# LayerNorm arithmetic of the next supertile emitted one expert later, with its two small column steps moved from VectorE to GpSimd and ScalarE

**Profiler page.** The page is one execution under the profiler, slowest core; times in us unless marked ns, Lnnn a source line. Parts: engine busy times, 40 slices in busy tenths (PEclk is TensorE's granted clock), DMA queues, the critical chain, the costliest instruction groups (busy, mean ns, idle before and its releaser), DMA issues.

```text
span 1302.7 us, 17336 instructions; the slowest of 8 cores (1293.9 to 1302.7 us)
## 1 busy us (share of the span) xinstructions
PE 904.6 (69%) x5698; PEld 551.7 (42%) x5760; DVE 691.0 (53%) x1381; ACT 454.3 (35%) x929; POOL 86.0 (7%) x220
## 2 busy tenths in 40 slices
PE   1222146666656486996996997898799699699874
PEld 0111135555444362652563553455365265265331
DVE  4777755656554534345454473573473463554643
ACT  4444433333332434215405504603612622531102
POOL 0000001111111100000000000000000000000000
PEclk9999997777766698998998999999899899899987
DMA  3333436888877934614653553461471461552570
GB/s 99 111 102 111 143 97 123 199 203 193 205 166 180 204 114 146 204 39 130 194 166 129 178 183 107 156 227 67 159 245 43 170 228 68 169 199 86 194 258 33
DMA packets 37673, 196.25 MB, mean 151 GB/s; under 512 B 5840, under 2 KB 7888, under 8 KB 30416
## 3 DMA queue, kind: packets, MB, share of 16 engines
q0 software_dynamic: 17280, 134.23, 35.6%
q1 hardware_dynamic: 20304, 60.91, 14.9%
HBM read 186.73 MB, written 25.17 MB: 163 GB/s over the span
## 4 chain that ended last, share of the span: by engine, by line
PE 55%; DVE 24%; ACT 6%; issue 6%; DMA 6%; DVEq 1%; SPq 0%; ACTq 0%; POOL 0%; POOLq 0%
PE pb L610 24%; PE pb L501 23%; DMA ebuf<-escr 5%; DVE qwb L271 4%; PE pb L664 4%; DVE sC L267 3%; DVE sC L555 2%; PE pb L277 2%; DVE wvT L292 2%; DVE wkT L292 2%; DVE sD L539 2%; DVE sD L549 2%; ACT sA L348 1%; ACT sA L339 1%; ACT xn_fm L414 1%
## 5 line engine op out<-in xcount | busy, mean ns | idle before, releaser
L610 PE MATMUL pb<-ebuf,xn_fm 128*128 128x512 bf16 x1994 | 463.0, 390 | 101.1 <-DVE moe L626 86.4
L610 PEld LDWEIGHTS pb<-ebuf,xn_fm 128*128 128x128 bf16 x2048 | 202.8, 100 | 354.6 <-issue 135.1
L626 DVE SCALAR_TENSOR_TENSOR moe<-pb,ohb,moe 128x512 bf16<-128x512 f32 x224 | 167.8, 749 | 77.9 <-PE pb L610 63.9
L277 PE MATMUL pb<-identb,qwb 128*128 128x128 bf16 x384 | 48.6, 306 | 212.7 <-DVE qwb L271 212.7
L501 PE MATMUL pb<-xn_fm,wkT 128*128 128x256 bf16 x1024 | 134.4, 300 | 7.0 <-ACT xn_fm L414 7.0
L277 PEld LDWEIGHTS pb<-identb,qwb 128*128 128x128 bf16 x384 | 37.2, 138 | 224.0 <-issue 224.0
L501 PEld LDWEIGHTS pb<-xn_fm,wkT 128*128 128x128 bf16 x1024 | 109.0, 107 | 32.3 <-issue 8.9
L501 PE MATMUL pb<-xn_fm,wvT 128*128 128x256 bf16 x1024 | 114.4, 273 | 2.7 <-DVE sC L523 2.7
L501 PEld LDWEIGHTS pb<-xn_fm,wvT 128*128 128x128 bf16 x1024 | 100.1, 98 | 16.1 <-issue 3.0
L257 ACT ACTIVATE sA<-stageQ 128x1024 f32<-128x1024 f32 x48 | 50.7, 1057 | 99.1 <-DVE sC L267 96.3
L523 DVE SCALAR_TENSOR_TENSOR sC<-sB,pb 128x512 f32<-128x512 f32 x64 | 39.7, 682 | 78.0 <-PE pb L501 78.0
(11 more groups left out here) (101 smaller groups left out, 838.0 us busy)
## 6 DMA issues: line engine op xcount, KB each, us to landing
ebuf<-escr POOLq DMA_DIRECT2D x48, 2048.0 KB, 10.2
ebuf<-ewt POOLq DMA_DIRECT2D x64, 256.0 KB, 15.4
escr<-ebuf POOLq DMA_DIRECT2D x8, 2048.0 KB, 8.4
stageQ<-wk SPq DMA_DIRECT2D x16, 512.0 KB, 3.7
stageQ<-wv SPq DMA_DIRECT2D x16, 512.0 KB, 3.8
xb<-xpre SPq DMA_DIRECT2D x16, 512.0 KB, 10.6
xb<-xmain SPq DMA_DIRECT2D x16, 512.0 KB, 13.5
stageQ<-xmain SPq DMA_DIRECT2D x16, 512.0 KB, 11.8
```

The source lines that it names most:

```text
L277: return [e.matmul(bank[:, i2 * 128:(i2 + 1) * 128], qwbf[:, (4 * q + i2) * 128:(4 * q + i2 + 1) * 128], ident[:], start=True, stop=True) ...
L610: ins.append(e.matmul(bank[:, 0:512], xnf[:, kc * ST + j * 128: kc * ST + (j + 1) * 128], kbuf[:, kc * D + nh * 512: kc * D + nh * 512 + 512],
L626: e.scalar_tensor_tensor(dst, bank[:, 0:512], ohcol, src2, ALU.mult, ALU.add)],
```

**Old kernel.**

| | us |
|---|---|
| time, median of 3 runs (lowest, highest) | 1305.61 (1304.83, 1306.21) |
| the profiled execution's own time | 1304.26 |
| its span on the slowest core, core 4 (all cores) | 1302.7 (1293.9 to 1302.7) |
| busy in the span: TensorE matmul / VectorE / ScalarE / GpSimd | 904.6 / 691.0 / 454.3 / 86.0 |
| stretch 800 to 900 us: matmul / VectorE / ScalarE busy | 85.1 / 51.0 / 36.3 |
| from 500 us on, TensorE's expert matmuls (line 610) waiting for VectorE's `moe` (line 626) | 86.4, in 15 waits, longest 9.8 |
| from 500 us on, the same matmuls waiting for a load of expert weights | 8.0, in 6 waits, longest 3.2 |

**Reference program.**

```python
x = L0_attn_x                       # (4, 4096, 1024) float32
xn = _layernorm(x, axis=-1)         # (x - mean) / sqrt(var + 1e-5)
# recurrent part: bitlinear = matmul with weights rounded to -s, 0, s
r = sigmoid(bitlinear(xn, Wr)); k = bitlinear(xn, Wk); v = bitlinear(xn, Wv)
cum = jnp.cumsum(k * v / clip(scale), axis=1)      # scale = exp(position * log_decay)
s = bitlinear(rmsnorm(r * cum * scale, ln_w), Wo)
# expert part: each token takes one of 8 experts by the largest gate score
expert_out = jnp.einsum('bsh,efh->bsef', xn, expert_w)
g = silu(xn + jnp.einsum('bsef,bse->bsf', expert_out, onehot))
return x + s * g
```

**Change tried.** The LayerNorm arithmetic of the next supertile (`emit_ln_math`) moves from hook 1 to hook 2; its load stays in hook 1. In the main part VectorE no longer makes `acol2` and `nbc`: GpSimd makes `nm` = -sum / D and copies `acol` to `acol2`, ScalarE makes `nbc` = `acol` * `nm`, GpSimd copies it to `nbc3`, and the pass that writes `xn_tm` reads `nbc3` and `acol2`. One step of VectorE (`nvar`) stays.

```diff
@@ emit_ln_math, main part
             else:
-                op("vector", lambda e: [
-                    e.tensor_scalar(acol2[:, 0:NSUB], acol[:, 0:NSUB], 1.0,
+                op("gpsimd", lambda e: [
+                    e.tensor_scalar(nm[:, 0:NSUB], t1c[:, 0:NSUB], -1.0 / D,
                                     None, ALU.mult)],
+                   reads=["t1c"], writes=["nm"])
+                op("gpsimd", lambda e: [
+                    e.tensor_copy(acol2[:, 0:NSUB], acol[:, 0:NSUB])],
                    reads=["acol"], writes=["acol2"])
-                op("vector", lambda e: [
-                    e.scalar_tensor_tensor(nbc[:, 0:NSUB], mcol[:, 0:NSUB], -1.0,
-                                           acol[:, 0:NSUB], ALU.mult, ALU.mult)],
-                   reads=["mcol", "acol"], writes=["nbc"])
+                op("scalar", lambda e: [
+                    e.activation(nbc[:, j:j + 1], acol[:, j:j + 1], AF.Identity,
+                                 scale=nm[:, j:j + 1])
+                    for j in range(NSUB)],
+                   reads=["acol", "nm"], writes=["nbc"])
+                op("gpsimd", lambda e: [
+                    e.tensor_copy(nbc3[:, 0:NSUB], nbc[:, 0:NSUB])],
+                   reads=["nbc"], writes=["nbc3"])
                 op("scalar", lambda e, xs=xs, xnt=xnt: [
                     e.activation(xnt[:, j * D:(j + 1) * D], xs[:, j * D:(j + 1) * D],
-                                 AF.Identity, bias=nbc[:, j:j + 1],
+                                 AF.Identity, bias=nbc3[:, j:j + 1],
                                  scale=acol2[:, j:j + 1])
                     for j in range(NSUB)],
-                    reads=[f"x{pp}", "nbc", "acol2"], writes=[f"xn_tm{pp}"])
+                    reads=[f"x{pp}", "nbc3", "acol2"], writes=[f"xn_tm{pp}"])
@@ hooks
                 if st + 1 < NST:
                     emit_ln_load(st + 1, (st + 1) % 2, xmain_h, prefix=False)
-                    emit_ln_math(st + 1, (st + 1) % 2, xmain_h, prefix=False)
 
             def h2():
                 if st + 1 < NST:
+                    emit_ln_math(st + 1, (st + 1) % 2, xmain_h, prefix=False)
                     emit_scan_ue(st + 1, (st + 1) % 2)
```

More of the change, by code:

```diff
@@ L189, in build_nc @@
         nbc = sb("nbc", [128, 2])
+        nbc3 = sb("nbc3", [128, 2])
+        nm = sb("nm", [128, 2])
         rsv = sb("rsv", [128, 2])
```

**Forecast.** TensorE was taken to be bound by VectorE's order, which waits at `nvar` and `acol2` before evicting expert 1. Seven times 5.0 us is 35 us, plus 2 to 3 us from loads: 1268 us, range 1258 to 1281.

**Outcome.** Change in run time: -0.84%.

The changed kernel takes 1294.08 us (median; before 1305.49 on the same chips). The ratio to before is 0.9916, 95% interval 0.9901 to 0.9932: 0.8% faster, about 11 us. Forecast were 1268 us, 1258 to 1281.

What follows compares the result with a forecast made beforehand.

Steps and rivals of the forecast that it cites:

- The mechanism up to expert 3 of each supertile: VectorE evicts expert 1 before the arithmetic, expert 2 starts 5.6 us earlier, ScalarE's chain then sets expert 3, 5.0 us earlier.
- VectorE stands at LayerNorm's waits while expert 1 lies finished; behind the evictions it doesn't: Seven of eight supertiles: waits at `nvar` and `acol2` delay expert 1's evictions, idling TensorE 9.53 us; moved, expert 2 starts 5.6 us earlier.
- ScalarE's chain then sets expert 3, 5.0 us earlier in each supertile: After `xn_tm` and the exponential, transposes' copies begin at about 820.8 and expert 3 at 824.2 rather than 829.13.
- that the way through GpSimd costs only its hops: Ahead of `xn_tm` in a supertile: two trips to GpSimd put it perhaps 0.6 us later, at 816.3.
- the way to the other side: Slow GpSimd steps make transposes and next load slip 6 us beyond the 5 won per supertile: about 1312 us; slower: 0.03.
- whether or not expert 2 begins at the low clock: The 5.0 us won per supertile hold at either clock in expert 2, since ScalarE's chain ends last.
- 2 to 3 us from fewer waits for other loads of expert weights: The load for expert 4 also starts earlier, which may take back 2 to 3 of 8.0 us of load waits.

**Why the prediction was wrong.**

Forecast were 1268 us, 37 less than before; 11 were measured. The mechanism up to expert 3 of each supertile was right, and two costs were missing: a late start of the first supertile, and a low TensorE clock in experts 3 and 4.

- **VectorE stands at LayerNorm's waits while expert 1 lies finished; behind the evictions it doesn't: right.** TensorE's wait ahead of expert 2 fell from a median of 9.5 us to 2.3 (56 supertiles), and what ended it was the load of the expert weights in 33 of them, as forecast. The forecast had the load land 10.2 us after its start; in the supertile shown it was there after 8.5.
- **ScalarE's chain then sets expert 3, 5.0 us earlier in each supertile: right, a little small.** From the end of expert 1 to the start of expert 3 the median fell from 22.9 to 16.9 us, 6.0 less, 42 us over seven supertiles. The changed kernel's `nvar` isn't held up (1.35 us of wait), and the two trips to GpSimd put `xn_tm` about 0.7 us later (0.6 estimated).
- **The step that failed first: that the way through GpSimd costs only its hops.** That was worked out for a supertile in the middle. The same function runs ahead of the first supertile, where GpSimd's queue holds the store of the last expert's cast weights, and the store waits for their load. The wait could be read ahead of the change: the kernel before has it too, 20.22 us, with nothing behind it that the transposes needed. In the changed kernel GpSimd stood 17.66 us there with the three tiny steps behind it, ScalarE waited 13.14 us, and TensorE waited 20.71 us at its first transposes instead of 7.11. With that one LayerNorm back on VectorE the kernel took 1278.5 us instead of 1294.1. The prediction had named a slow GpSimd as the way to the other side, but in every supertile and at 3%; it looked at the wrong place. The Trainium skill, "DMA: Bandwidth & Descriptors", section "Anatomy of one DMA — SWDGE (gpsimd) path", says that a DMA's wait on a semaphore happens on the issuing sequencer ahead of dispatch; the trace agrees, with those 17.66 us during which GpSimd ran nothing.
- **The step that failed second: that 5.0 us won at the start of expert 3 are 5.0 us won in the supertile, "whether or not expert 2 begins at the low clock".** The prediction asked for the clock only in expert 2 and let experts 3 and 4 take as long as before. In expert 2 the high level now mostly holds (7.07 us, before 9.8). But expert 2 now ends before `xn_tm` is there; TensorE waits about 2.5 us, then does short transposes with waits between them, and the granted clock falls to its lower level (a mean of 0.54 there, 0.83 over the next 16.3 us, in the supertile shown). Experts 3 and 4 took 16.2 us (median) instead of 13.8, over 15.5 in 46 of 56 supertiles where before it was 1 of 56; in the 7 supertiles in which the transposes followed expert 2 at once, never. That is 2.4 us for each of some six supertiles of a core, about 14 us. Unused matmuls put into those gaps brought the two experts back to 13.8 us and the time from 1278.5 to 1268.4 us.
- **A small term: 2 to 3 us from fewer waits for other loads of expert weights.** Ahead of the experts other than expert 2 these waits summed to 4.2 us before and 3.1 after (mean of the eight cores), 1 us less.
- **The sum.** 42 won up to expert 3, less 13.6 at the start, less 14 to the clock, is about 14 to 15 us; the dies' medians fell by 14.6 and 16.3 us. The slowest core fell by 12.0 only, from 1302.7 to 1290.7: it is 7 to 8 us above the medians, before it was 4 to 5. Its third interval between supertiles is 101.3 us where 98.7 is usual, and VectorE waited 4.12 us there for a store of the output. What spreads the cores wasn't tried and stays open.

The main cause of the measured gain is the place alone. With only the arithmetic moved behind expert 1's evictions, and both small steps left on VectorE, the kernel took 1269.3 us, 36 less than before. The change of engines gives 25 of that back: 15 or 16 at the start, through GpSimd's queue, and 9 in the supertiles, where experts 3 and 4 are slow in 49 of 56 (a mean of 16.1 us) against 12 (14.8). That this comes from `xn_tm`, which is some 0.7 us later, is likely for a part and not shown: expert 2 also more often began at the low clock with only the move, behind longer waits whose reason stays open. With only the engines changed and the arithmetic in its old place the kernel took 1302.1 us.

**What to carry to other kernels.**

Before giving a small step to a "free" engine, look at what stands ahead of it in that engine's queue at every place where the function is called, the first call above all: an engine that is 7% busy can still stand for 18 us at a DMA's wait. Where VectorE holds finished PSUM banks, moving the waiting step behind the evictions may be all that is needed. And when a long wait of TensorE is shortened, ask where the next short ones lie: the low clock can move to the work behind them.

**What the runs showed of the hardware that was not expected.**

A single wait of TensorE of 2 to 3 us ahead of expert 2 mostly left the clock high where dense matmuls followed (7.07 us for its 32 matmuls in 45 supertiles of 56), while a wait of about 2.5 us followed by 5 us of transposes, in which TensorE was busy 2.45 us, came with 0.54 in them and 0.83 behind. A 4.22 us wait in the run with only the move had expert 2 at 0.82. The 21 unused matmuls of each supertile, 0.23 us each (11 in 2.54 us), made the kernel 10 us faster. The low clock seldom lay both in expert 2 and behind it: with only the move, 29 of the 30 supertiles in which expert 2 took over 7.5 us had fast experts 3 and 4, and in the changed kernel all 45 with a fast expert 2 had slow ones. And two GpSimd steps of 0.2 us on 128x2 elements with a ScalarE step between them took `xn_tm` from some 0.4 to 1.1 us behind `acol`.
